# Half of the feed-forward's second product turned around, its scales applied at eviction

### What does this kernel compute?

```python
def reference(x, ctx, mask, ...):                        # x: 16 x 512 x 512
    x = x + attn(layernorm(x), ctx, ctx, mask, ...)
    h = layernorm(x) * gamma + beta
    w1 = (fc1_q - 128) * fc1_scales per 128 rows          # 512 x 2048, codes 0..127
    y = silu(h @ w1 + fc1_bias)
    w2 = (fc2_q - 128) * fc2_scales per 128 rows          # 2048 x 512, codes 0..127
    return x + 0.5 * (y @ w2 + fc2_bias)
```

### What was edited?

The last 256 of the 512 output columns are computed turned around. For these columns the codes of the second weight matrix are loaded into the array, 128 by 128, and `a` streams, 512 tokens; the product has the output columns on the partitions. The codes are kept without their scale and added to the part of the first product's codes that is split and searched for low parts, so two passes do (three in batch 0). The scale is applied at each step's eviction: VectorE scales and adds one half into a sum, ScalarE scales the other and GpSimd adds it. Once a batch the two sums are transposed back by TensorE, eight 128x128 transposes, and added to the output. The first 256 columns are computed as before with streams of 256 columns, two token tiles to a PSUM bank. Tanh, multiplication and split are replaced by two Silu activations of ScalarE, one that writes the high part and one that writes the value itself. The affine part of the residual moves from ScalarE to VectorE, and the store of a batch waits for all of its outputs.

```diff
+NS = 2
+DW = DM - NS * P
+CODES = DM + NS * P
...
+CODE_HI, CODE_LO = slice(0, CODES), slice(CODES, 2 * CODES)
+W2_HI, W2_LO = slice(2 * CODES, 2 * CODES + DW), slice(2 * CODES + DW, 2 * CODES + 2 * DW)
+W_ROW = 2 * CODES + 2 * DW
...
     def split_lo(dve, f):
         dve.wait_ge(w2_hi, f + 1)
-        nc.vector.scalar_tensor_tensor(out=w[f][:, W2 + LO, :], in0=w_f32[f][:, W2 + LO, :], scalar=0.25,
-                                       in1=w[f][:, W2 + HI, :].bitcast(F32),
+        nc.vector.scalar_tensor_tensor(out=w[f][:, W2_LO], in0=w_f32[f][:, W2_LO], scalar=0.5,
+                                       in1=w[f][:, W2_HI].bitcast(F32),
                                        op0=ALU.mult, op1=ALU.subtract).then_inc(w2_lo, 1)
     def peak_of_lo(dve, f):
+        n = CODES // P
         dve.wait_ge(c_lo, f + 1)
-        nc.vector.tensor_reduce(lo_peak[:, f * KT:(f + 1) * KT],
-                                w[f][:, C_LO, :].rearrange("p (k n) -> p k n", n=P).bitcast(F32), AX.X, ALU.max,
+        nc.vector.tensor_reduce(lo_peak[:, f * n:(f + 1) * n],
+                                w[f][:, CODE_LO].rearrange("p (k n) -> p k n", n=P).bitcast(F32), AX.X, ALU.max,
                                 apply_absolute_value=True).then_inc(peaked, 1)
...
+            def sum_z0(b, f):
+                if exists(b) and f:
+                    pool.wait_ge(z0_scaled, b * NF + (f + 1))
+                    wait(pool, z0_summed, b * (NF - 1) + (f - 1))
+                    nc.gpsimd.tensor_tensor(z_sum[:, 0, :], z_sum[:, 0, :], z_part[:, f % 2, :],
+                                            ALU.add).then_inc(z0_summed, 1)
...
-            def tanh(b, f):
-                if exists(b):
-                    act.wait_ge(added, (b * NF + (f + 1)) * ADDS)
-                    nc.scalar.activation(th[:, f % 2, :], y[:, f % 2, :], ACT.Tanh, scale=0.5).then_inc(th_done, 1)
-            def a_his(b, f):
+            def activate(b, f):
                 if exists(b):
                     n = b * NF + f
-                    act.wait_ge(a_done, n + 1)
-                    wait(act, f2_done, n - 1)
-                    nc.scalar.activation(a[:, f % 2, HI, :], y[:, f % 2, :], ACT.Copy).then_inc(a_hi, 1)
+                    act.wait_ge(added, (n + 1) * ADDS)
+                    wait(act, z_full, (n - 1) * NS)
+                    nc.scalar.activation(a[:, f % 2, HI, :], y[:, f % 2, :], ACT.Silu).then_inc(a_hi, 1)
+                    nc.scalar.activation(y[:, f % 2, :], y[:, f % 2, :], ACT.Silu).then_inc(silu_done, 1)
+            def scale_z0(b, f):
+                if exists(b):
+                    n = b * NF + f
+                    act.wait_ge(z_full, n * NS + 1)
+                    if f:
+                        wait(act, z0_summed, b * (NF - 1) + (f - 2))
+                        nc.scalar.activation(z_part[:, f % 2, :], z_bank[0][:, :], ACT.Copy,
+                                             scale=s2_col[:, 0, f:f + 1]).then_inc(z0_scaled, 1)
+                    else:
+                        wait(act, z_turned, b * NS - NS + 1)
+                        nc.scalar.activation(z_sum[:, 0, :], z_bank[0][:, :], ACT.Identity,
+                                             scale=s2_col[:, 0, f:f + 1], bias=b2_col[:, 0:1]).then_inc(z0_scaled, 1)
...
-                    tanh(*back(b, f, 1))
...
-                    a_his(*back(b, f, 1))
+                    activate(*back(b, f, 1))
...
+                    scale_z0(*back(b, f, 2))
...
+            def make_r(b, par, t):
+                if exists(b):
+                    dve.wait_ge(h_done, b * TT + (t + 1))
+                    nc.vector.tensor_scalar(x2[par][:, t, :], x2[par][:, t, :], u_scale[:, t:t + 1],
+                                            u_shift[:, t:t + 1], ALU.mult, ALU.add).then_inc(r_done, 1)
...
-            def activate(b, f):
-                if exists(b):
-                    dve.wait_ge(th_done, b * NF + (f + 1))
-                    nc.vector.scalar_tensor_tensor(out=y[:, f % 2, :], in0=th[:, f % 2, :], scalar=1.0,
-                                                   in1=y[:, f % 2, :], op0=ALU.add, op1=ALU.mult).then_inc(a_done, 1)
-            def outputs(b, par, tiles):
-                if exists(b):
-                    for t in tiles:
-                        if t < TT - 1:
-                            dve.wait_ge(acc_full, b * (TT - 1) + (t + 1))
-                        else:
-                            dve.wait_ge(f2_done, b * NF + NF)
-                        dve.wait_ge(res_done, b * TT + (t + 1))
-                        nc.vector.tensor_tensor(x2[par][:, t, :], acc[:, t, :], x2[par][:, t, :],
-                                                ALU.add).then_inc(out_ready, 1)
+            def sum_z1(b, f):
+                if exists(b):
+                    n = b * NF + f
+                    dve.wait_ge(z_full, n * NS + 2)
+                    if f:
+                        dve.wait_ge(z1_summed, n)
+                        nc.vector.scalar_tensor_tensor(out=z_sum[:, 1, :], in0=z_bank[1][:, :],
+                                                       scalar=s2_col[:, 1, f:f + 1], in1=z_sum[:, 1, :],
+                                                       op0=ALU.mult, op1=ALU.add).then_inc(z1_summed, 1)
+                    else:
+                        wait(dve, z_turned, b * NS)
+                        nc.vector.tensor_scalar(z_sum[:, 1, :], z_bank[1][:, :], s2_col[:, 1, f:f + 1],
+                                                b2_col[:, 1:2], ALU.mult, ALU.add).then_inc(z1_summed, 1)
+            def output_rows(b, par, j):
+                if exists(b):
+                    dve.wait_ge(acc_full, b * PAIRS + (j + 1))
+                    dve.wait_ge(res_done, b * TT + TT)
+                    rows = x2[par][:, 2 * j:2 * j + 2, 0:DW]
+                    nc.vector.tensor_tensor(rows, acc[:, 2 * j:2 * j + 2, :], rows, ALU.add).then_inc(out_ready, 1)
+            def output_turned(b, par, c):
+                if exists(b):
+                    dve.wait_ge(z_turned, b * NS + (c + 1))
+                    rows = x2[par][:, :, DW + c * P:DW + (c + 1) * P]
+                    nc.vector.tensor_tensor(rows, g_bank[c][:, :].rearrange("p (t n) -> p t n", n=P), rows,
+                                            ALU.add).then_inc(out_ready, 1)
...
                     add_group(b, f, 2)
                     if first(b) and f + AHEAD + 1 < NF:
                         head.dequantise(dve, f + AHEAD + 1)
+                    add_group(b, f, 3)
                     if f == 1:
-                        outputs(b - 1, 1 - par, (0, 1))
-                    add_group(b, f, 3)
+                        output_rows(b - 1, 1 - par, 0)
+                        output_rows(b - 1, 1 - par, 1)
+                    if f == 2:
+                        output_turned(b - 1, 1 - par, 0)
+                        output_turned(b - 1, 1 - par, 1)
...
+                    if f in NEXT_RES:
+                        make_r(b + 1, 1 - par, NEXT_RES[f])
+                    sum_z1(*back(b, f, 2))
...
+                    if f == 3 and k < NS and exists(b - 1):
+                        pe.wait_ge(out_ready, (b - 1) * OUTS + PAIRS + (k + 1))
...
+            def fc2_rows(b, f):
+                if not exists(b):
+                    return
+                pe.wait_ge(a_lo, b * NF + (f + 1))
+                if first(b):
+                    pe.wait_ge(w2_lo, f + 1)
+                for t in range(TT):
+                    if f == 0 and t % 2 == 0 and exists(b - 1):
+                        pe.wait_ge(out_ready, (b - 1) * OUTS + (t // 2 + 1))
+                    for i, (s, m) in enumerate(PASSES):
+                        mm = nc.tensor.matmul(acc[:, t, :], a[:, f % 2, s, t * P:(t + 1) * P],
+                                              w[f][:, (W2_HI, W2_LO)[m]],
+                                              start=(f == 0 and i == 0 and t % 2 == 0),
+                                              stop=(f == NF - 1 and i == 2), skip_group_check=True)
+                    if f == NF - 1 and t % 2:
+                        mm.then_inc(acc_full, 1)
+            def fc2_turned(b, f, lo):
                 if not exists(b):
                     return
                 n = b * NF + f
-                pe.wait_ge(a_lo, n + 1)
-                if first(b):
-                    pe.wait_ge(w2_lo, f + 1)
-                for t in range(TT):
-                    if f == 0 and exists(b - 1):
-                        pe.wait_ge(out_ready, b * TT + (t - 3))
-                    for i, (s, m) in enumerate(PASSES):
-                        mm = nc.tensor.matmul(acc[:, t, :], a[:, f % 2, s, t * P:(t + 1) * P], w[f][:, W2 + m, :],
-                                              start=(f == 0 and i == 0), stop=(f == NF - 1 and i == 2))
-                    if f == NF - 1 and t < TT - 1:
-                        mm.then_inc(acc_full, 1)
-                mm.then_inc(f2_done, 1)
+                for c in range(NS):
```

(173 more changed lines are left out.)

27 lines of the change are left out of this document (11 added, 16 removed).

### Where does the old version spend its time?

The page is one execution under the profiler, slowest core; times in us unless marked ns, Lnnn a source line. Parts: engine busy times, 40 slices in busy tenths (PEclk is TensorE's granted clock), DMA queues, the critical chain, the costliest instruction groups (busy, mean ns, idle before and its releaser), DMA issues.

```text
span 2179.5 us, 31709 instructions
## 1 busy us (share of the span) xinstructions
PE 2059.2 (94%) x9656; PEld 1676.2 (77%) x9656; DVE 1549.2 (71%) x2294; ACT 1224.8 (56%) x2567; POOL 815.2 (37%) x633
## 2 busy tenths in 40 slices
PE   6779999999999999788999999999999999999999
PEld 6567887888888887566777777777777777777777
DVE  3478888888888886795676667667666666666665
ACT  3266666676666664453555554564555455455453
POOL 1023332333333333453434434443443443444342
PEclk9889999999999999898999999999999999999999
DMA  9712333222332213421011001101101100110100
GB/s 215 167 39 59 102 95 85 77 76 73 100 93 80 83 50 128 150 88 40 1 39 39 6 34 39 39 0 39 39 0 39 39 15 24 39 39 0 39 20 20
DMA packets 148023, 127.87 MB, mean 59 GB/s; under 512 B 88720, under 2 KB 99216, under 8 KB 147936
## 3 DMA queue, kind: packets, MB, share of 16 engines
q1 hardware_dynamic: 147936, 126.89, 19.8%
HBM read 83.21 MB, written 43.65 MB: 58 GB/s over the span
## 4 chain that ended last, share of the span: by engine, by line
PE 36%; issue 9%; POOL 7%; DVE 5%; ACT 1%; DVEq 0%; POOLq 0%; ACTq 0%
PE acc L1533 22%; PE g_bank L1515 7%; PE g_bank L1519 7%; POOL a L1302 3%; DVE y L1430 3%; POOL hT L1295 2%; POOL x L1288 2%; ACT y L1364 1%; PE g_bank L1493 1%; DVE x L1447 1%; DVE w_f L1090 1%; POOL rstds L1110 0%; DVE y L1436 0%; DVE lo_peak L1101 0%; DVE stats L1068 0%
## 5 line engine op out<-in xcount | busy, mean ns | idle before, releaser
L1430 DVE SCALAR_TENSOR_TENSOR y<-g_bank,s_col,y 128x512 f32<-128x512 f32 x768 | 573.9, 747 | 415.3 <-ACT y L1364 381.6
L1533 PE MATMUL acc<-w,a 128*128 128x512 f32 x3072 | 762.2, 397 | 0.2 <-POOL a L1302 0.2
L1533 PEld LDWEIGHTS acc<-w,a 128*128 128x128 f32 x3072 | 576.2, 189 | 138.3 <-POOL a L1302 2.6
L1302 POOL TENSOR_TENSOR a<-y,a 128x512 fp32r<-128x512 f32 x256 | 331.5, 1295 | 613.4 <-ACT a L1377 612.7
L1515 PE MATMUL g_bank<-hT,w 128*128 128x512 f32 x1024 | 415.2, 405 | 31.2 <-DVE y L1430 15.5
L1519 PE MATMUL g_bank<-hT,w 128*128 128x512 f32 x1024 | 404.0, 394 | 0.0
L1364 ACT ACTIVATE y<-g_bank,b_col,s_col 128x512 f32<-128x512 f32 x256 | 199.1, 778 | 322.4 <-PE g_bank L1519 206.1
L1377 ACT ACTIVATE a<-y 128x512 fp32r<-128x512 f32 x256 | 162.2, 634 | 261.7 <-DVE y L1436 261.7
L583 POOL TENSOR_TENSOR prob<-prob,inv 128x1232 f32<-128x1232 f32 x64 | 144.1, 2251 | 432.4 <-DVE inv L765 432.4
L645 ACT ACTIVATE prob<-prob,neg_peak 128x77 f32<-128x77 f32 x1024 | 274.9, 356 | 2.2 <-DVE neg_peak L757 2.2
L1515 PEld LDWEIGHTS g_bank<-hT,w 128*128 128x128 f32 x1024 | 193.6, 189 | 93.8 <-DVE y L1430 26.2
(11 more groups left out here) (90 smaller groups left out, 2210.9 us busy)
## 6 DMA issues: line engine op xcount, KB each, us to landing
x_sb<-in_x SPq DMA_DIRECT2D x16, 1024.0 KB, 6.0
res<-in_x SPq DMA_DIRECT2D x64, 256.0 KB, 3.1
x_kept_dram<-res SPq DMA_DIRECT2D x64, 256.0 KB, 2.0
x<-x_kept_dram SPq DMA_DIRECT2D x16, 1024.0 KB, 5.3
out_x<-x SPq DMA_DIRECT2D x64, 256.0 KB, 2.0
w_codes<-in_fc_q SPq DMA_DIRECT2D x32, 256.0 KB, 3.0
k_kept_dram<-k_out SPq DMA_DIRECT2D x32, 154.0 KB, 6.1
k_diag<-k_kept_dram SPq DMA_DIRECT2D x64, 77.0 KB, 3.5
```

Source lines behind the costliest of these rows:

```text
L1302: nc.gpsimd.tensor_tensor(a[:, f % 2, LO, :], y[:, f % 2, :], a[:, f % 2, HI, :].bitcast(F32), ALU.subtract).then_inc(a_lo, 1)
L1430: nc.vector.scalar_tensor_tensor(out=y[:, f % 2, :], in0=g_bank[k][:, :], scalar=s1_col[:, k, f:f + 1], in1=y[:, f % 2, :], op0=ALU.mult, ...
L1533: mm = nc.tensor.matmul(acc[:, t, :], a[:, f % 2, s, t * P:(t + 1) * P], w[f][:, W2 + m, :], start=(f == 0 and i == 0), stop=(f == NF - 1 ...
```

### How fast was the old version?

| What | Value |
|---|---|
| time, median of three | 2173.52 us |
| profiled execution, span | 2179.5 us |
| TensorE busy in matmuls | 2059.2 us (94%) |
| VectorE, ScalarE, GpSimd busy | 1549.2, 1224.8, 815.2 us |
| second product, 128x512 matmul | x3072, mean 397 ns |
| its weight load, 128x128 | x3072, mean 189 ns |
| VectorE: scale and add a group | x768, mean 747 ns |
| ScalarE: evict a group from PSUM / tanh / high part | 778 / 622 / 634 ns |
| GpSimd: low part of `a` | x256, mean 1295 ns |

### What was expected?

TensorE was taken to bound the feed-forward from batch 1: about 0.35 us less a step, some 4.5 us a batch, 68 us over 15 batches, with a tail about 3 us longer. Predicted 2108 us, range 2088 to 2150.

### Faster or slower?

The edit saved 3.0% of the run time.

The changed kernel takes 2111.6 us (median of four runs, 2110.03 to 2113.37) against 2174.72 us for the kernel before, measured beside it: a ratio of 0.9704, 95% interval 0.969 to 0.9717. The prediction was 2108 us, range 2088 to 2150. The profiled execution has a span of 2111.6 us; before it was 2179.5 us.

What follows compares the result with a forecast made beforehand.

Steps and rivals of the forecast that it cites:

- That TensorE bounds the feed-forward from batch 1 on: Feed-forward from batch 1: TensorE sets the pace, busy 297.7 of 300 us at a granted clock of 1.00.
- The step's gain: Second product, each step: upright half 1.5 us plus turned half 0.93 in place of 2.80, about 0.35 us less.
- The rival that weight loads of 189 ns would bound them: Upright half: 256-column matmuls no faster than their weight loads; step 0.4 us longer, kernel about 2275 us; slower given 0.10.
- What a batch gives of that: Each later batch: 5.6 us saved, less eight transposes at 0.1 us and about 0.3 us bank wait, some 4.5 us.
- Batch 0 gives nothing: Batch 0: no gain, as VectorE fills it, 34.9 of 36 us, and its work there stays about the same.
- That ScalarE, VectorE and GpSimd stay under a step of 4.3 us: Work per step on the other engines: ScalarE about 3.4 us, VectorE 3.5, GpSimd 3.2, all under 4.3.
- That the later store and fetch of the next rows do no harm: Batch's store and the fetch behind it: 3 to 4 us later; VectorE may wait at step 4 but has slack.
- The tail: After the last batch: two evictions, a GpSimd sum and transposes make it longer, about 3 us.

### Why was the prediction right?

The main cause: in steady state TensorE sets the pace, and its step fell from 4.66 to 4.21 us, because the turned half of the second product needs two passes where three were run. With the third pass put back in that half the step was 4.69 us and the kernel took 2203 us, slower than the 2178 us of the kernel before, measured beside it; so neither the turning nor the new eviction is the gain. Batches 1 to 14 gave 63.9 us of the 67.9 us between the two profiled spans.

Point by point:

- **That TensorE bounds the feed-forward from batch 1 on: right.** With the Silu alone in the old kernel VectorE's load fell from 196 to 161 us of 300, and the step stayed at 4.66 us with TensorE busy 299 of 300.
- **The step's gain, forecast at 0.35 us: mis-sized, 0.45 measured.** The forecast put a 256-column matmul at 0.127 us, on the line between the 512-column matmuls (0.233) and a burst of twelve 308-column matmuls, read as 0.148 each from its first start to the next group's. The first distance of that burst, behind transposes, is 0.227 us; the others are 0.137 to 0.145 from start to start, median 0.141, and the line between that and 0.232 at 512 columns gives 0.118; the 256-column matmuls took 0.119 (1.43 us for twelve). The rival that weight loads of 189 ns would bound them is ruled out: each of the twelve has its own load, 190 ns long in the profile, and they came every 0.119 us. By the Trainium skill ("TensorE: Matmul & The Clock Gate", section "Back-to-back issue gap") the gap of an isolated matmul is 262 cycles at 256 columns and 518 at 512, at 2.4 GHz, an estimate of 0.109 and 0.216 us and of 0.42 us gained a step; the trace has 0.119, 0.232 and 0.45. The same section's 131 ns for sustained matmuls of 512 columns is not what this kernel shows: they came every 0.232 us.
- **What a batch gives of that, forecast at 4.5 us: right in sum (4.6), by luck, as errors on both sides cancel.** 16 quiet steps give 16 x 0.45 = 7.2 us, where the forecast had 5.6. The eight transposes cost 0.87 us, close to the 0.8 forecast, and the banks they borrow cost no wait, where 0.3 was forecast; an old wait for the output additions went with them and gave 0.55 back. But losses came that the forecast had not seen. In step 15 GpSimd runs the next batch's low part, then the new sum, then the low part of `a`, and TensorE waits for the last: the step takes 5.07 us, 0.87 more than a quiet one. Steps 9 and 10 together gain 0.5 us less than two quiet ones. With the sum moved behind the low part of `a`, the loss in step 15 and most of that in steps 9 and 10 went, and the kernel took 2098.95 us. And at each return of the loop, every second batch, TensorE loses about 1.4 us (five times).
- **Batch 0 gives nothing: right in sum (+1.5 us), for reasons that the forecast had only half.** It left the Silu out of the sum. Early in batch 0, where VectorE is full, the Silu counts: with the Silu alone in the old kernel the batch took 101.0 us instead of 116.9, and the turned half took 17 back: with both, VectorE is busy 36.0 of 36 us (wider conversion and search for low parts, a sum a step, the affine part). The 1.5 us themselves say little: with the third pass put back in the later batches, which leaves TensorE's work in batch 0 as it is, batch 0 took 116.6 us.
- **That ScalarE, VectorE and GpSimd stay under a step of 4.3 us: right, but only with the Silu, to which the forecast gave no credit.** It put them at 3.4, 3.5 and 3.2 us a step; the steady window has 3.0, 3.5 and 3.2. With the turned half and the old activation the kernel took 2239.85 us, 62 more than before. There no engine is full (TensorE 276 of 300 us, VectorE 246), and TensorE waits for `a` and for banks. VectorE's 246 us are 4.14 us a step, under the 4.21 us of a quiet step, and that was not enough. That engines which run in order and wait on each other in a ring need slack is my reading of those waits, and was not tested by itself. My expectation of at most 2150 us for that kernel, from the sum of VectorE's work, missed this.
- **That the later store and fetch of the next rows do no harm: right in most batches.** The forecast had it 3 to 4 us later; in most batches the fetch starts about 18.0 us into the batch instead of 15.3, and VectorE waits about 2 us a batch for the rows at step 4 (16.6 us in eight batches). In eleven of the 14 batches TensorE's steps 4 and 5 still take 4.20 to 4.23 us. In the other three the fetch starts 19.2 to 21.7 us into the batch, and step 5 takes 4.58 to 5.04 us, 1.6 us lost in all.
- **The tail: about 2 us longer, forecast 3.** The last batch and its tail took 2.5 us less than before, where a batch in the middle gave 4.6.

The parts of the change, taken in one order: Silu alone 21 us faster; the turned half on top of it 45 us more. In the other order: turned half alone 62 us slower, the Silu then 128 us faster. The two parts can't be priced one by one and added.

What stays open is the idle stretch at the loop's return, some 7 us in all. Work queued behind TensorE's last wait does not cover it: with 14 matmuls there instead of two the kernel took 2111.79 us and the stretch was the same. The traces point at the loading of instructions, though no run tested it. The profile lists DMA queues of the kind "instruction"; from 1230 to 1950 us, after the first pass through the loop, the kernel before moves nothing on the one named q8, and the changed kernel moves 43 packets of 16 KB (queue and kind: packets, MB, share of 16 engines; first before, then after):

```profile
q14 instruction: 24, 0.20, 0.1%
```

```profile
q8 instruction: 43, 0.70, 0.4%
q14 instruction: 46, 0.38, 0.2%
```

At each of the five returns such a packet landed 1.6 to 1.8 us before the first matmul that ended the idle stretch. The same holds, at 1.55 to 1.81 us, for the 20 returns in the four variants of the changed kernel. The old kernel with the Silu alone has neither the idle stretch nor a packet on that queue from 1204 to 1994 us.

### What carries over to other kernels?

Where one operand of a split product is exact in the low-precision format, as the integer codes are here, look for the orientation that lets it stay unscaled: the scale then moves to the eviction and a pass goes. Count the streamed columns of a step for the gain, and read the distance of short matmuls from start to start, past the first of a burst. Before trusting that the other engines fit under the shorter step, follow the in-order chain that feeds the next product: an operation added ahead of it on any engine (here 1.3 us on GpSimd) is paid for where the chain is tightest.

### What did the hardware show beside that?

VectorE's affine part of the residual (128x512, both ends in SBUF) had a fixed shape but took two times. Of its 44 executions from 1100 to 1900 us half took 0.54 us and half 1.14 to 1.17. All the long ones began some 0.43 us into a GpSimd operation and ended about 0.28 us behind its end; the short ones began in the last 0.2 us of one. Timelines of VectorE and of GpSimd after, over one long case:

```profile
1288.99 1.15 DVE L1456 TENSOR_SCALAR x<-x,u_scale,u_shift 128x512 f32<-128x512 f32 x1
```

```profile
1288.57 1.29 POOL L1327 TENSOR_TENSOR z_sum<-z_sum,z_part 128x512 f32<-128x512 f32 x1
1289.81 1.48 POOL L1319 TENSOR_TENSOR a<-y,a 128x512 fp32r<-128x512 f32 x1
```

The VectorE operation began 0.42 us into a GpSimd one and took 1.15 us, and the GpSimd operation after it took 1.48 instead of 1.29. The Trainium skill ("SBUF — State Buffer", section "Who interferes with whom") has VectorE's `tensor_scalar` in its two-port mode and GpSimd share one pair of ports, held for a whole instruction; the trace agrees that the two slow each other, but does not show the mode. It was not on the path here: TensorE showed no wait for this operation. In batch 0, where VectorE is full, the conversion of the codes, an operation of the same kind, took 1173 ns on average before and 731 with the Silu alone; that the port is the reason there was not tested.
